# Mask loads of a two-layer graph attention kernel in pieces of 4 KB in place of 16 KB

## What was changed

`RUN` is the largest last dimension, in bytes of source, that a mask load may give to one piece of the transfer. It goes from 16384 to 4096, so that the 16 KB row of a partition is moved as four pieces of 4 KB instead of one. Loads, their order, their waits and their places stay.

```diff
@@ -29,7 +29,7 @@
 EARLY = 5
 SCRATCH = 8192
-RUN = 16384
+RUN = 4096
 GAP = 64
```

## The computation

```python
def layer(h, adj, W, a):                  # L0; L1 is the same with W.T
    Wh = h @ W
    e = leaky_relu((Wh @ a1)[:, None] + (Wh @ a2)[None, :], 0.2)
    scores = where(adj > 0, e, -9e15)     # adj: 8192 x 8192 int32, about 0.2% ones
    attention = softmax(scores, axis=1)
    return elu(attention @ Wh)

h = maximum(layernorm(x), 0); x = x + layer(h, adj, L0_W, L0_a)   # x: 8192 x 64
h = maximum(layernorm(x), 0); x = x + layer(h, adj, L1_W, L1_a)
return x
```

## The kernel as it stood

| | us |
|---|---|
| time, median of 3 runs | 855.53 (854.76 to 857.7) |
| the profiled execution | 858.99 |
| its span, slowest core (all cores) | 856.7 (848.5 to 856.7) |

### Its profile

The page is one execution under the profiler, slowest core; times in us unless marked ns, Lnnn a source line. Parts: engine busy times, 40 slices in busy tenths (PEclk is TensorE's granted clock), DMA queues, the critical chain, the costliest instruction groups (busy, mean ns, idle before and its releaser), DMA issues. The chain is left out here.

```text
span 856.7 us, 21907 instructions; the slowest of 8 cores (848.5 to 856.7 us)
## 1 busy us (share of the span) xinstructions
PE 647.5 (76%) x9598; PEld 629.2 (73%) x9598; DVE 664.9 (78%) x870; ACT 719.8 (84%) x836; POOL 104.1 (12%) x171
## 2 busy tenths in 40 slices
PE   1578887875987588876878759966797758778784
PEld 0478887875987588876878759966797758777784
DVE  3689879859896788666888679976897677979686
ACT  0499999889795988669999999869998599989675
POOL 4331000100111000010001000010110100020101
PEclk9999999997998899988999879989899879999998
DMA  9999999999999999999999999999999999999910
GB/s 145 82 82 83 82 85 86 85 86 84 86 85 85 85 85 85 86 85 86 85 85 86 84 85 85 85 86 85 86 86 86 85 85 84 86 85 86 82 13 17
DMA packets 19253, 71.04 MB, mean 83 GB/s; under 512 B 2128, under 2 KB 2512, under 8 KB 19024
## 3 DMA queue, kind: packets, MB, share of 16 engines
q0 software_dynamic: 18432, 67.12, 95.1%
q1 hardware_dynamic: 576, 2.36, 1.0%
q10 hardware_dynamic: 144, 0.10, 0.0%
HBM read 270.63 MB, written 0.26 MB: 316 GB/s over the span
## 5 line engine op out<-in xcount | busy, mean ns | idle before, releaser
L880 PE MATMUL acc<-G,a 128*128 128x130 f16 x7776 | 518.9, 229 | 102.2 <-DVE a L1181 96.7
L880 PEld LDWEIGHTS acc<-G,a 128*128 128x128 fp8e4 x7776 | 500.2, 102 | 112.3 <-DVE a L1181 99.0
L632 ACT ACTIVATE a<-srow,bigd 128x1024 uint8<-128x1024 f32 x448 | 475.4, 1144 | 26.9 <-PE acc L880 26.8
L1173 DVE TENSOR_TENSOR a<-ring,a 128x1024 uint32<-128x1024 uint32 x98 | 119.8, 1222 | 109.3 <-ACT a L632 68.1
L469 POOL DMA_DIRECT2D ring<-adj x105 | 56.7, 540 | 617.0 <-DVE a L1181 606.4
L1163 DVE TENSOR_TENSOR entries<-entries,ring 128x1024 uint32<-128x1024 uint32 x99 | 120.6, 1219 | 0.0
L1181 DVE TENSOR_TENSOR a<-ring,a 128x1024 uint32<-128x1024 uint32 x98 | 119.4, 1218 | 0.0
L926 PE MATMUL S<-late 128*128 128x130 f16 x384 | 51.0, 222 | 19.6 <-issue 19.6
L667 ACT ACTIVATE late<-srow,bigd 128x1024 uint8<-128x1024 f32 x56 | 59.5, 1139 | 0.0
L926 PEld LDWEIGHTS S<-late 128*128 128x128 fp8e4 x384 | 38.1, 99 | 20.7 <-issue 20.7
L926 PE MATMUL S<-late,kept 128*128 128x130 f16 x384 | 51.3, 224 | 0.0
(11 more groups left out here) (170 smaller groups left out, 629.7 us busy)
## 6 DMA issues: line engine op xcount, KB each, us to landing
ring<-adj POOLq DMA_DIRECT2D x105, 512.0 KB, 26.0
kept<-adj POOLq DMA_DIRECT2D x18, 512.0 KB, 54.4
late<-adj POOLq DMA_DIRECT2D x5, 512.0 KB, 96.3
xs<-x SPq DMA_DIRECT2D x1, 1792.0 KB, 15.3
xs<-x SPq DMA_DIRECT2D x1, 256.0 KB, 3.8
out<-ex SPq DMA_DIRECT2D x2, 128.0 KB, 2.3
wp<-weights ACTq DMA_DIRECT2D x1, 98.0 KB, 4.0
```

What stands on the lines that cost most here:

```text
L632: r = nc.scalar.activation(to[:, b], srow_of(0, g)[:, 0:rows], ACT.Relu, bias=bigd[0][:, blocks * l + b:blocks * l + b + 1], scale=BIG)
L880: r = nc.tensor.matmul(chunk(g, k), tile[:, n, b * P:(b + 1) * P].bitcast(FP8), G0[:, near_blocks * l + n, c].rearrange("p t e -> p (t e)" ...
L1173: tts(u32(to), u32(tile), u32(to), ALU.bitwise_and).then_inc(a1_ready, 1)
```

## Timing with the edit

The edit cost 2.6% of the run time.

The kernel with the change takes 878.52 us (median of 4 runs, 877.87 to 880.08), the kernel before 855.25 us (4 runs, 854.76 to 857.7). The ratio is 1.0265, with a 95% interval of 1.0248 to 1.0282: 23.3 us more.

The account below looks back on a forecast made before the run. The prediction took the mask load stream, with DMA engines full from 20 to 810 us, as the bound. Stream and tail were to stay, with 1.5 us for later first issues: 855.5 + 1.5 = 857 us, range 851 to 890.

Parts of the forecast that it names:

- what bounds the kernel: Mask loads from 20 to 810 us: the stream bounds the kernel, DMA engines full at 82 to 86 GB/s written.
- if HBM sets this rate, four packets share those 0.80 us and the stream ends as before: Mask stream: with HBM as the limit, four 4 KB packets take the 0.80 us of one 16 KB packet; no time added.
- later first issues: Start of the kernel: first issues reach the engines later, 1 to 2 us, taken as 1.5 us.
- The stated way to the other side: Mask stream: a fixed cost per packet that HBM's limit does not hide, about 910 us; slower had chance 0.42.
- The 0.18 us: First 40 us: a packet's fixed cost, from two terms fitted to the engine times of queue 1 and queue 0.
- The tenth of it: Mask stream: were only a tenth of 0.18 us a packet exposed, 49152 more packets would add 55 us.
- GpSimd's part: Mask load issues: even at four times 0.54 us, 2.2 us, below the 6.2 us between loads, so the queue stays fed.
- the tail: Behind the last load, 810 to 857 us: does not change.
- no gain: Mask stream: faster would need finer pieces to share HBM better, which no row supports; faster had chance 0.15.

## Afterwards

### Why the prediction was right in its range and wrong in its size

**The main cause.** Cutting each 16 KB row of the mask into four pieces adds 49152 packets to a stream of loads that keeps the 16 DMA engines full from 20 us to the end of the loads, and each of them costs about 7.6 ns of its engine's time while all eight cores read; 49152 x 7.6 / 16 is the 23.3 us. A kernel that does nothing but this stream, on eight cores, showed it by itself: 809.45 us in rows of 16 KB, 832.65 us in pieces of 4 KB, 23.2 us apart. The measured times side by side ("ns a packet" is the time added, times 16 engines, over the packets added):

| what ran | packets added | us added | ns a packet |
|---|---|---|---|
| the change (4 KB) | 49152 | 23.3 | 7.6 |
| only the last 102 loads in 4 KB | 39168 | 17.4 | 7.1 |
| all loads in 8 KB | 16384 | 6.7 | 6.5 |
| all loads in 2 KB, less 46 us of a dry stream | 114688 | 55 | 7.6 |
| the stream alone, eight cores, 4 KB | 49152 | 23.2 | 7.6 |
| the stream alone, one core, 4 KB | 49152 | 9.1 | 3.0 |
| the stream alone, one core, 2 KB | 114688 | 23.1 | 3.2 |

The rows on the whole kernel, but the first, are from one chip, where 7 runs of the kernel before gave 845.93 us; the 6.7 us of the 8 KB pieces have an interval of 5.3 to 9.8, so the 6.5 ns are not clear of the others.

**Right: what bounds the kernel.** The prediction said that the mask stream bounds it, since the DMA engines are full at 82 to 86 GB/s written until 810 us. The stream's loss and the kernel's are the same 23 us, and VectorE's and ScalarE's busy times moved by less than 2 us.

**Wrong: "if HBM sets this rate, four packets share those 0.80 us and the stream ends as before".** The 0.80 us are the engine time that a row of 16 KB took. This is the step that failed, and the term behind it was mis-sized: 1.5 us were put down for the whole change, all of it for later first issues, and 23.3 were measured. The limit that the other cores' reads set here did not hide the cost per packet. The stream was 640.9 us long on one core alone and 807.3 us on eight, so the reads of the other cores slow it; yet finer pieces cost 23 us on eight cores and 9 us on one. That slowing did not soak up the packets' cost; with it the cost was larger. On the cost of a packet the Trainium skill, "DMA: Bandwidth & Descriptors", section "Why small descriptors are slow (HBM only)", names a fixed overhead of about 3 cycles. By an estimate from the 850 MHz that the same page gives for the fabric, that is 3.5 ns; the streams on one core alone, with 3.0 and 3.2 ns, come near it, and the 7.6 ns on eight cores do not, so there the measurement decides.

**The stated way to the other side was the right mechanism at the wrong size.** It said that each packet has a fixed cost that the memory's limit does not hide, and gave 910 us, from a tenth of 0.18 us, 18 ns, a packet. It measured 7.6 ns and 878.5 us. The 0.18 us came from fitting the engine time of two queues in the first 40 us. Packet records overlap and the two queues shared the engines, so such a fit says little of a packet's cost; which of the two spoiled it was not tested. The tenth of it was a guess. The range, 851 to 890 us, held the time because it leaned towards this case, and not because the sum was right: the sum said next to no change, and the chance for slower was 0.42.

**Wrong: GpSimd's part.** The prediction said that the queue stays fed and that an issue may take four times as long. The issue took 747 ns against 540. But GpSimd stood at its issues of mask loads from 32 to 84 us, nine times, 40 us in all, with no semaphore to wait for. It stood for room for descriptors, the entries that tell a DMA engine what to move: the kernel with whole rows and a quarter of the memory for descriptors shows nine such waits, 44.1 us. The longest time from issue to landing was 114.1 us before and 98.5 us after; at 6.1 and 6.3 us a load that is by estimate 19 loads on the way before and 16 after. The prediction did not see this wait. The queue did stay fed under the change (a DMA share of 1.06 to 1.08 on every core from 180 to 220 us), so it cost nothing that can be seen there: with the first 26 loads kept whole and the wait gone the loss was 17.4 us, where 102/128 of 22.4 is 17.9. Made by itself, with whole rows and the smaller memory, it cost 7.3 us, as the late start left the engines dry near 210 us; with pieces of 2 KB the dry stretch cost some 46 us.

**Right: the tail, and no gain.** The time behind the last load was to stay, and nothing was to get faster. Nothing spoke for a faster stream, and none came. Busy times in the last 47 us are alike before and after (ACT 29.64 and 29.65 us).

**What stays open** is why a packet costs 7.6 ns under load and 3 ns alone. A limit on how many packets an engine has under way, each then carrying fewer bytes against a longer wait, would do it; so would a memory that serves short reads less well. The traces of the stream alone narrow it. By the mask queue's share times 16 engines times the span, the packet records of one row of 16 KB add up to 628 ns whole and 695 ns in four pieces on one core, and to 780 and 849 ns on eight. So the cut lengthens the records by 67 and 69 ns, as much alone as under load. What differs is how far they overlap: the span, times 16 engines, grew by 9 ns a row on one core and by 23 on eight. The cost under load is thus overlap between packets that is lost, which speaks against a memory that takes longer over each short read. What undoes the overlap no run shows, nor whether one neighbour or all seven cores make the load.

### What to carry to other kernels

In a kernel that is bound by its transfers, count the packets. Here, with pieces of 2 to 8 KB and all eight cores streaming, the time added was the packets added, times 6.5 to 7.6 ns, over 16 engines, even though the memory looked like the limit. Take the longest contiguous piece that the layout gives. And when the pieces of a software-issued load get more, check that the descriptors of all loads meant to be in flight still fit, because the issuing engine stands still with its other work when they do not.

### What the runs showed of the hardware

- In the kernel that only loads, in whole rows, one core alone reads at 425 GB/s over the span, each of eight at 338 GB/s. The Trainium skill, "HBM Reference", section "Specifications (TRN2)", says that a core streaming alone gets about 425 GB/s, bounded by its DMA engines, and about 358 with its neighbour; the runs agree with the first, and lie some 6% below the second, with all eight cores reading, so for this stream the measured 338 counts.
- A DMA share above 1 is no measure of load. It was 1.03, 1.12 and 1.24 on one core in pieces of 16, 4 and 2 KB, for streams of 640.9, 650.0 and 664.0 us.
- GpSimd's issue of one load of 512 KB took 537 ns with one piece per row, 716 with two, 740 with four and 876 with eight: it grows slowly with the number of descriptors.
- With 8192 for the descriptors' memory, by estimate from 98.5 us to landing at 6.3 us a load, some 16 loads of four pieces per row were under way when GpSimd stood still. Such a wait carries no semaphore, and the trace puts it down to "issue".
